# Selecting scale rows on TensorE with one-hot rows instead of gathering them, in a two-layer transformer block

### What does this kernel compute?

```python
def block(x):                         # x: [4, 512, 512] float32
    xn = layernorm(x)
    x = x + attn0(xn) + lora_moe(xn)  # conv (3 taps) -> q, k, v -> block-causal attention (blocks of 128, 16 heads of 64)
                                      # base matmul + top-2 of 8 LoRA experts
    xn = layernorm(x)
    return x + attn1(xn) + gptq_ffn(xn)   # attn1: 32 heads attend to each other within one token

def dequant(qw, qz, sc, g_idx):       # 4-bit weights, W[i,j] = sc[g[i],j] * (wq[i,j] - (zq[g[i],j] + 1))
    return sc[g_idx] * (unpack(qw) - (unpack(qz) + 1.0)[g_idx])

def gptq_ffn(x):
    w_gu = dequant(qweight_gu, qzeros_gu, scales_gu, g_idx_gu)      # [512, 2752], 4 groups
    gate, up = x @ w_gu[:, :1376], x @ w_gu[:, 1376:]
    w_d = dequant(qweight_down, qzeros_down, scales_down, g_idx_down)
    return (silu(gate) * up) @ w_d
```

### What was edited?

The scales of gu are no longer gathered. A table of the four groups' scales is loaded to four sets of four partitions (0, 32, 64, 96), GpSimd compares the group indices with the group numbers to make one-hot rows, and TensorE multiplies one-hot rows by table in six chunks of up to 512 columns, four matmuls each (one for each tile k, of four partitions); ScalarE copies each result from PSUM to gu. Chunks 0 and 1 come ahead of the transposes of x, and chunks 2, 3, 4 and 5 behind the convolution's steps 2, 4, 6 and 7 (of 0 to 11). Only the packed zeros are still gathered, on GpSimd, all four tiles behind the normalisation. VectorE unpacks all four tiles ahead of the odd keys, where each half of a tile waits for the chunks that it reads; nothing of gu is left in the attention steps or in the second layer. The packed weights of all four tiles are loaded earlier, the loads of x are split between the queues of SyncE and ScalarE, and the normalisation and the transposes go tile by tile. The eleven semaphores of the gathers for d become one.

```diff
 def layer0(nc, ctx, at, ps, x, w_conv_in, w_rest_in, bias_f, proj_b, base_b, ident, ident_bf, causal, iota8,
-           w1_in, gu_packed_in, d_packed_in, gu_table, d_table, index_in, keep):
+           w1_in, gu_packed_in, gu_scales, gu_zeros, index_rows, d_packed_in, d_table, index_in, keep):
     x1, idf, w_conv, xin, w1, gu, idx, w1_loaded, w, dpk, sh, bf = (keep[n] for n in "x1 idf w_conv xin w1 gu idx w1_loaded w_rest dpk sh bf".split())
     def sem(name):
...
     sb = at.small
+    CHUNKS = [slice(c, min(c + 512, GU_COLS)) for c in range(0, GU_COLS, 512)]
+    EARLY_CHUNKS = 2
+    CHUNK_AFTER = {2: 2, 4: 3, 6: 4, 7: 5}
     pk, zt = at.row(at.stage + KEYS_AT, (("pk", [P, KD, GU_COLS // 4], U32), ("zt", [P, 2, GU_COLS // 4], U32)))
...
     o, brow2, neg = at.row(at.stage + KEYS_AT + 6 * GU_COLS, (("o", [P, NPAIR, L], F32), ("brow2", [P, D], F32), ("neg", [P, HG * P], BF16)))
+    tab, = at.row(at.stage + 4 * (KD * LC + 3 * L + 2 * NPAIR * L), (("tab", [P, GU_COLS], F32),))
+    ir, near, same, wrapped, chosen = at.row(at.stage + 4 * (KD * LC + 3 * L + 2 * NPAIR * L + 3 * HG * P + 2 * HG * P + NPAIR * L), (
+        ("ir", [P, P], I32), ("near", [P, P], F32), ("same", [P, P], F32), ("wrapped", [P, P], F32), ("chosen", [P, P], F32)))
     idb = sb("idb", [P, P], BF16)
...
-    EARLY = 2
-    S_PREPARED = {5: 2}
-    S_SCALED = {6: (2, 0), 7: (2, 1)}
-    GATHER_AFTER = {1: conv_in[2], 2: rest_in[3], 3: rest_in[4]}
     S_RESIDUAL = 4
...
     def gu_scaled(dve, k, half):
...
         dve.wait_ge(gu_sum, k + 1)
+        dve.wait_ge(chunk_out, KD * (len(CHUNKS) // 2 - 1, len(CHUNKS) - 1)[half] + k + 1)
         v = gu[:, k, c]
...
-    keep["gu_steps"] = (gu_nibbles, gu_turned, gu_split, gu_summed, gu_scaled)
     def mm_bank(use, hg=0):
...
         def packed(k):
...
-        sp.dma_start(sh[:], index_in).then_inc(index_loaded, 16)
-        for t in range(NTC):
+        for t in (0, 2):
             sp.dma_start(xin[0:tile_rows(t), t, :], x[t * P:t * P + tile_rows(t), :]).then_inc(x_in[t], 16)
+        for k in range(KD // 2, KD):
+            sp.dma_start(tab[P // KD * k:P // KD * k + G_GU, :], gu_scales).then_inc(tab_in, 16)
         sp.dma_start(idf[:], ident).then_inc(ident_in, 16)
...
             sp.dma_start(w_conv[:, c], w_conv_in[:, c]).then_inc(conv_in[n], 16)
-            if n <= EARLY:
-                packed(n - 1)
+            packed(n - 1)
         sp.dma_start(bf[:], bias_f).then_inc(const_in, 16)
...
-        for n in range(3):
+        rest(0)
+        rest(1)
+        packed(KD - 1)
+        for n in range(2, len(REST_LOADS)):
             rest(n)
-        rest(3)
-        rest(4)
-        packed(2)
-        rest(5)
-        rest(6)
-        packed(3)
         sp.wait_ge(conv_full, 3)
...
     def on_pool(pool):
+        def choose():
+
+            def step(n, ins):
+                ins.then_inc(choice_chain, 1)
+                pool.wait_ge(choice_chain, n)
+
+            group = sh[:, C_GROUP:C_GROUP + 1].bitcast(F32)
+            pool.wait_ge(rows_in, 16)
+            step(1, pool.tensor_copy(near[:], ir[:]))
+            step(2, pool.tensor_scalar(near[:], near[:], float(-G_GU), float(G_GU - 1), ALU.max, ALU.min))
+            pool.wait_ge(index_loaded, 16)
+            pool.tensor_scalar(same[:], near[:], group, None, ALU.is_equal)
+            step(3, pool.tensor_scalar(wrapped[:], near[:], float(G_GU), group, ALU.add, ALU.is_equal))
+            pool.tensor_tensor(chosen[:], same[:], wrapped[:], ALU.add).then_inc(chosen_ready, 1)
+
         def gather(k):
-            pool.indirect_dma_start(gu[:, k, :], None, gu_table, bass.IndirectOffsetOnAxis(idx[:, k:k + 1], 0)).then_inc(gu_in[k], 16)
+            pool.indirect_dma_start(gu[:, k, GU_COLS:GU_ROW], None, gu_zeros, bass.IndirectOffsetOnAxis(idx[:, k:k + 1], 0)).then_inc(gu_in[k], 16)
...
         pool.wait_ge(mhalf_set, 1)
+        choose()
+        for n, c in enumerate((slice(0, 1), slice(1, NTC))):
+            pool.wait_ge(ve_ready, n + 1)
+            pool.tensor_tensor(rstd[:, c], veps[:, c], mhalf[:, c], ALU.pow).then_inc(rstd_ready, 1)
+        pool.wait_ge(index_ready, 1)
+        for k in range(KD):
+            gather(k)
+        pool.wait_ge(xn_ready, NTC)
         for half in range(2):
...
             pool.wait_ge(kh_zeroed, half + 1)
-        pool.wait_ge(index_ready, 1)
-        gather(0)
-        pool.wait_ge(ve_ready, 1)
-        pool.tensor_tensor(rstd[:], veps[:], mhalf[:], ALU.pow).then_inc(rstd_ready, 1)
-        for k in range(1, KD):
-            if k in GATHER_AFTER:
-                pool.wait_ge(GATHER_AFTER[k], 16)
-            gather(k)
         for s in range(STEPS):
...
         for n in range(D_FIRST):
-            pool.indirect_dma_start(keep["d"][:, n, :], None, d_table, bass.IndirectOffsetOnAxis(idx[:, KD + n:KD + n + 1], 0)).then_inc(keep["d_in"][n], 16)
+            pool.indirect_dma_start(keep["d"][:, n, :], None, d_table, bass.IndirectOffsetOnAxis(idx[:, KD + n:KD + n + 1], 0)).then_inc(keep["d_in"], 16)
         pool.wait_ge(base_read, 1)
         for n in range(D_FIRST, D_SECOND):
-            pool.indirect_dma_start(keep["d"][:, n, :], None, d_table, bass.IndirectOffsetOnAxis(idx[:, KD + n:KD + n + 1], 0)).then_inc(keep["d_in"][n], 16)
+            pool.indirect_dma_start(keep["d"][:, n, :], None, d_table, bass.IndirectOffsetOnAxis(idx[:, KD + n:KD + n + 1], 0)).then_inc(keep["d_in"], 16)
     def on_act(act):
+        def spread_out(n):
+            c = CHUNKS[n]
+            for k in range(KD):
+                act.wait_ge(chunk_full, KD * n + k + 1)
+                act.activation(gu[:, k, c], ps[:, CHOICE[n % 2 if n < EARLY_CHUNKS else 0][k], 0:c.stop - c.start], ACT.Copy).then_inc(chunk_out, 1)
+
         def bias(col, r=slice(0, P)):
...
+        act.dma_start(xin[0:tile_rows(1), 1, :], x[P:P + tile_rows(1), :]).then_inc(x_in[1], 16)
+        act.dma_start(ir[:], index_rows).then_inc(rows_in, 16)
+        act.dma_start(sh[:], index_in).then_inc(index_loaded, 16)
+        for k in range(KD // 2):
+            act.dma_start(tab[P // KD * k:P // KD * k + G_GU, :], gu_scales).then_inc(tab_in, 16)
+        for n in range(EARLY_CHUNKS):
+            spread_out(n)
         for k in range(0, KD, 2):
...
             act.activation(xT[:, k, :], ps[:, XT + k, 0:LC], ACT.Copy).then_inc(xT_act, 1)
+        for n in range(EARLY_CHUNKS, len(CHUNKS)):
+            spread_out(n)
         act.wait_ge(const_in, 16 * N_CONST)
...
     def on_dve(dve):
         def norm():
-            for t in range(NTC):
+            def stats_of(t):
                 dve.wait_ge(x_in[t], 16)
                 dve.bn_stats(stats[0:tile_rows(t), t, :], xin[0:tile_rows(t), t, :]).then_inc(st_done, 1)
+
+            def moments_of(t):
+                dve.wait_ge(st_done, t + 1)
+                carry(dve)
+                dve.bn_aggr(mv[0:tile_rows(t), t, :], stats[0:tile_rows(t), t, :]).then_inc(mv_done, 1)
+
+            def guarded(first, end, n):
+                dve.wait_ge(mv_done, end)
+                dve.tensor_scalar(veps[:, first:end], mv[:, first:end, 1], EPS, None, ALU.add).then_inc(ve_ready, 1)
+
             dve.wait_ge(zeroed, 1)
-            for t in range(NTC):
-                dve.wait_ge(st_done, NTC)
-                carry(dve)
-                dve.bn_aggr(mv[0:tile_rows(t), t, :], stats[0:tile_rows(t), t, :]).then_inc(st_done, 1)
-            dve.wait_ge(st_done, 2 * NTC)
-            dve.tensor_scalar(veps[:], mv[:, :, 1], EPS, None, ALU.add).then_inc(ve_ready, 1)
-            dve.wait_ge(rstd_ready, 1)
+            stats_of(0)
+            stats_of(1)
+            moments_of(0)
+            guarded(0, 1, 1)
+            stats_of(2)
+            moments_of(1)
+            moments_of(2)
+            guarded(1, NTC, 2)
             for t in range(NTC):
                 v = xin[0:tile_rows(t), t, :]
+                dve.wait_ge(rstd_ready, min(t, 1) + 1)
                 dve.tensor_scalar(v, v, mv[0:tile_rows(t), t, 0:1], rstd[0:tile_rows(t), t:t + 1], ALU.subtract, ALU.mult).then_inc(xn_ready, 1)
         def indices():
...
+        norm()
         indices()
-        norm()
         for k in range(1, KD, 2):
...
             dve.tensor_copy(xT[:, k, :], ps[:, XT + k, 0:LC]).then_inc(xT_dve, 1)
-        for k in range(EARLY):
+        def prepared(k):
             gu_nibbles(dve, k)
...
             gu_summed(dve, k)
+
+        prepared(0)
+        gu_scaled(dve, 0, 0)
+        prepared(1)
+        gu_scaled(dve, 0, 1)
+        for k in range(1, KD):
+            if k > 1:
+                prepared(k)
             for half in range(2):
...
                 ROUTER[S_ROUTER.index(s)]()
-            if s in S_PREPARED:
-                gu_nibbles(dve, S_PREPARED[s])
-                gu_turned(dve, S_PREPARED[s])
-                gu_split(dve, S_PREPARED[s])
-                gu_summed(dve, S_PREPARED[s])
-            if s in S_SCALED:
-                gu_scaled(dve, *S_SCALED[s])
         for t in range(NT):
...
```

(59 more changed lines are left out.)

### Where does the old version spend its time?

One profiled execution on the slowest core, in us unless ns is written; L12 is line 12 of the kernel. 1 busy time (PEld: TensorE's weight loads), 2 busy tenths in 40 slices (PEclk: granted clock), 3 DMA queues, 4 the chain that ended last, 5 costly groups with the idle time before them and its releaser, 6 DMA issues.

```text
span 198.4 us, 2971 instructions; the slowest of 8 cores (193.5 to 198.4 us)
## 1 busy us (share of the span) xinstructions
PE 167.1 (84%) x1162; PEld 124.6 (63%) x1162; DVE 116.6 (59%) x207; ACT 55.4 (28%) x149; POOL 67.3 (34%) x64
## 2 busy tenths in 40 slices
PE   0079999249999997698099899999999999999993
PEld 0047887148776573463088774888787778888740
DVE  4631650661668599921835952799947896271622
ACT  2010004104574704312014352567022226120000
POOL 7400200140023454287724794760003092120300
PEclk9999999957999999969959999999999999999998
DMA  3999999999999930039851249683000000000002
GB/s 59 275 297 309 316 293 287 323 328 299 331 266 341 260 101 0 0 92 191 243 131 41 79 130 224 168 215 102 3 3 0 0 0 3 3 3 0 0 0 106
DMA packets 10513, 28.88 MB, mean 146 GB/s; under 512 B 1602, under 2 KB 4930, under 8 KB 9476
## 3 DMA queue, kind: packets, MB, share of 16 engines
q1 hardware_dynamic: 9044, 18.97, 34.1%
q0 software_dynamic: 1456, 9.73, 16.6%
HBM read 26.60 MB, written 2.10 MB: 145 GB/s over the span
## 4 chain that ended last, share of the span: by engine, by line
PE 60%; DMA 11%; DVE 10%; SPq 6%; issue 5%; ACT 4%; POOL 2%; DVEq 0%
PE ps L1177 19%; DMA w_rest<-w_rest_in 11%; PE ps L1184 10%; PE ps L1118 6%; PE ps L1126 3%; PE ps L1137 2%; PE ps L1152 2%; SPq L292 2%; PE ps L655 2%; PE ps L662 2%; DVE mx L512 2%; PE ps L641 2%; PE ps L710 1%; ACT prob L372 1%; PE ps L677 1%
## 5 line engine op out<-in xcount | busy, mean ns | idle before, releaser
L1177 PE MATMUL ps<-xT,gu 128*128 128x256 f32 x176 | 39.3, 379 | 0.0
L1177 PEld LDWEIGHTS ps<-xT,gu 128*128 128x128 f32 x176 | 33.4, 190 | 8.0 <-issue 3.8
L1184 PE MATMUL ps<-d,h 128*128 128x512 f32 x44 | 20.6, 601 | 0.0
L600 PE MATMUL ps<-xT,w_conv 128*128 128x256 f32 x72 | 18.4, 424 | 0.0
L332 POOL TENSOR_TENSOR prob<-prob,rsum 128x512 f32<-128x512 f32 x8 | 8.3, 1038 | 29.4 <-DVE rsum L522 29.4
L600 PEld LDWEIGHTS ps<-xT,w_conv 128*128 128x128 f32 x72 | 15.4, 216 | 2.6
L1118 PE MATMUL ps<-xT,w 128*128 128x256 f32 x64 | 16.2, 417 | 0.5 <-DVE rf L972 0.5
L372 ACT ACTIVATE prob<-ps,nmx 128x128 f32<-128x128 f32 x32 | 11.3, 367 | 17.1 <-DVE nmx L516 17.1
L313 POOL DMA_INDIRECT gu<-gu_table,idx x4 | 5.3, 1329 | 30.3 <-DMA w_rest<-w_rest_in 16.2
L1118 PEld LDWEIGHTS ps<-xT,w 128*128 128x128 f32 x64 | 13.5, 214 | 3.0 <-issue 0.9
L1058 DVE SCALAR_TENSOR_TENSOR gs<-th,ps 128x256 f32<-128x256 f32 x11 | 4.6, 420 | 16.6 <-ACT th L942 16.6
(11 more groups left out here) (138 smaller groups left out, 320.0 us busy)
## 6 DMA issues: line engine op xcount, KB each, us to landing
w<-w_in SPq DMA_DIRECT2D x3, 1024.0 KB, 29.4
w_rest<-w_rest_in SPq DMA_DIRECT2D x5, 512.0 KB, 21.6
w_conv<-w_conv_in SPq DMA_DIRECT2D x4, 576.0 KB, 12.8
qk_dram<-qk SPq DMA_DIRECT2D x8, 192.0 KB, 3.9
qb<-qk_dram SPq DMA_DIRECT2D x6, 256.0 KB, 5.1
kb<-qk_dram SPq DMA_DIRECT2D x6, 256.0 KB, 5.5
pk<-gu_packed_in SPq DMA_DIRECT2D x4, 352.0 KB, 18.4
w_rest<-w_rest_in SPq DMA_DIRECT2D x1, 1024.0 KB, 19.8
```

The lines of the kernel that those rows point to most:

```text
L600: last = pe.matmul(ps[:, CONV[m], 0:L], w_conv[:, c + m * W:c + (m + 1) * W], xT[:, k, j:j + L], start=first, stop=end)
L1177: last = pe.matmul(ps[:, MM + m % 2, up * L:(up + 1) * L], gu_tile(m, k, up), xT[:, k, :], start=(k == 0), stop=(k == KD - 1))
L1184: last = pe.matmul(ps[:, ACC + t, :], h[:, n % NH, t * P:(t + 1) * P], d[:, n, 0:D], start=(n == 0), stop=(n == FT - 1), skip_group_check= ...
```

### What were the times without the change?

| | |
|---|---|
| median of 3 runs | 199.18 us (199.03 to 200.71) |
| profiled execution | 200.22 us |
| span of its slowest core (core 3) | 198.4 us |
| spans of the eight cores | 193.5 to 198.4 us, granted clock 0.948 to 0.974 |
| busy share of that span | TensorE 84%, VectorE 59%, GpSimd 34%, ScalarE 28% |
| DMA | 28.88 MB, of it 9.73 MB on the software queue (the gathers) |

### Faster or slower?

New time over old: 1.0558, so slower.

The changed kernel took 211.73 us (median of 5 runs, 211.69 to 212.17) beside 200.71 us for the kernel before in the same comparison (199.18 in its first three runs): a ratio of 1.0558, 95% interval 1.0494 to 1.0622. A later comparison of the same two kernels gave 1.0537 (1.0463 to 1.0611). In some executions the cores of one die run longer at a lower granted clock; the ratios with an interval leave those executions out, the medians take in all. The profiled execution took 211.69 us; its slowest core, core 3 again, has a span of 209.7 us.

A forecast was written before the change was run, and what follows sets the result against it. The prediction took VectorE, not TensorE, to hold the first 43 us, with the odd keys ending 9 us later and 4 us given back afterwards: 199.2 + 9 - 4 = 204 us, range 198.5 to 209 us.

The forecast's parts named there:

- 9 more for the early stage: First 43 us: the odd keys end near 51.5 us, 9 us later than before, and all behind them shifts.
- 4 given back later: Unpacking no longer done later: 2.5 us given back in the attention steps, 1.5 in the second layer, 4 in all.
- what bounds the stage: First 43 us: VectorE, not TensorE, holds the kernel; the adapter projection waits for the odd keys until 42.56 us.
- 17.6 us of scaling and preparing: VectorE behind the chunk 5 wait: three half scalings, two whole tiles and the odd keys, 4.7 + 12 + 0.9 us.
- when chunk 5 is there: TensorE makes chunk 5 after eight of twelve convolution steps; its copy was expected near 34 us.
- The start of the convolution: TensorE, first stage: the early chunks let the convolution start near 15.5 us.
- Eight convolution steps: TensorE, ahead of chunk 5: eight of the twelve steps take 10.5 us.
- Chunks 2 to 5: TensorE, among the convolution steps: these chunks take about 7.5 us.
- the 2.2 estimated: TensorE: a chunk of four 512-column matmuls, partly overlapping, takes 2.2 us instead of 3.60 one after the other.
- The prediction's way to a faster kernel: Row groups wholly at once: chunk 5 copied by 28 us, odd keys end near 45.5, time 197 us; chance of faster 0.13.
- The prediction's sum of +5: Whole kernel: 9 us later in the early stage, 4 us given back later; 199.2 + 9 - 4 = 204 us.

### Why was the prediction right in direction and wrong in size?

**The main cause.** The change makes the kernel 5.6% slower (211.73 us) mainly because VectorE unpacks all four tiles of gu ahead of the odd keys of the first head group, and 17.2 us of that (36.51 to 53.75, odd keys included) stand behind the copy of chunk 5, TensorE's last chunk of scales. The adapter projection, which waits for these keys, starts 11.3 us later (53.86 instead of 42.56 on the slowest core). With only VectorE's order changed, so that four scalings instead of seven and two preparations stand behind the last chunk, it started at 48.27 and the ratio fell from 1.056 to 1.024. With tiles 2 and 3 back at their old places it started at 45.59; with the gathers of d left out as well, the kernel took 201.92 us, within 0.4% of the kernel before without these gathers, where the changed kernel without them took 209.15.

**The steps that failed.** The prediction was 204 us: 199.2 for the kernel before, 9 more for the early stage, 4 given back later. Two of these terms were wrong. The early stage cost 11.3 us on the slowest core, since chunk 5 was copied at 36.5 us and not at 34. And the 4 us did not reach that core, since it lost them again in the late wait, which the prediction did not have. Besides, the kernel before took 200.71 us in the comparison. These three make about 2.3, 4 and 1.5 of the 7.7 us between prediction and measurement.

**Right: what bounds the stage.** The prediction said that VectorE, not TensorE, holds the stage, and that the odd keys would end near 51.5 us behind 17.6 us of scaling and preparing. They ended at 53.75 behind 17.2: the work was sized rightly, its start was not.

**Wrong in parts: when chunk 5 is there.** The prediction put its copy near 34 us; VectorE went on at 36.5. Three terms were off and partly cancelled, which was luck. The start of the convolution was put at 15.5 and was 17.9: the first two chunks waited for the table until 11.0 us (the one-hot rows were there at 10.6) and then took 3.80 us. Eight convolution steps were put at 10.5 us and took 14.2: the first three alone took 7.19, 18 instructions at 0.40 us each, where later ones take 0.23. The kernel before has such a slow start too: of its 72 instructions 14 ran from 15 to 20 us and 25 from 20 to 25, and its twelve steps took 18.45 us, so eight by their share 12.3. More than 10.5 could have been read there. Chunks 2 to 5 were put at 7.5 us and took 4.5, since one chunk of 512 columns took 1.07 us (25.01 to 26.08) and not the 2.2 estimated: four matmuls in four row groups ran 3.2 times as fast as four through the whole array (3.43 us in the chain of the kernel before). The Trainium skill ("TensorE: Matmul & The Clock Gate", Part 3, Measured speedup vs the span model) gives 3.07 times for four row tiles of 32 rows and 512 columns; the 3.2 of this trace, with four rows each, is close to it. The prediction's way to a faster kernel, row groups wholly at once at 0.9 us a chunk, thus nearly came true in its condition, and the time still went up: the late start and the slow first steps put chunk 5 at 36.5 us, where that way had 28.

**Right on undisturbed cores only: what is given back.** The prediction counted 4 us, 2.5 in the attention steps and 1.5 in the second layer. On the two cores that nothing else disturbs in either kernel it was 3.05 and 1.09, and 3.29 and 0.35. On the slowest core the attention steps took 1.65 us more, the second layer 1.65 less, and nothing was left.

**Missing: the late wait beside the gathers of d.** On three or four cores of one die ScalarE stood idle for up to 6.8 us ahead of its copy of o, the attention's weighted sums. TensorE's signal for these sums came up to 4 us after the end that the rows give them, and ScalarE followed the signal within 0.03 us. Replacing nine gathers by a fill with zeros took these idle times away on all eight cores and brought the changed kernel to 209.15 us beside 202.25 for the kernel before (1.034, of medians and without an interval, instead of 1.056 and 1.054): about 4 us. The kernel before lost 1.4 us by its gathers (200.82 without them); there only two cores show signals late, by 0.5 to 2.0 us. Without gathers the two kernels differ by 8.3 us; with the 2.6 to 3 us by which the gathers cost the changed kernel more, that makes the 11 measured. The prediction's sum of +5 left this term out. The gathers are not enough by themselves: with tiles 2 and 3 back at their old places they were all there, and no core showed the late wait.

**What stays open.** What TensorE does between the rows of its last weighted sums and its signal; why the wait falls on one die, and why it comes with the gathers in one order of VectorE's work and not in another; and whether the transfers or GpSimd's work on them cause it: the fill took both away, and no run separates them. Open is also why the convolution's first steps run slowly.

### What carries over to other kernels?

Moving work off a later stage pays only where the engine that takes it has idle time in that stage; here two tiles of about 6 us of VectorE work each were put ahead of an operation on which TensorE waits, for 4 us given back later. When several pieces wait for one late piece, run first all that does not wait for it: that alone took about 3 points off a loss of 5.6%. Where an engine seems to wait for something that is done, look at when the signal came: a row's end can be modelled. And take the slowest core's result apart against a core that nothing disturbs before giving one cause to the whole difference.

### What did the runs show of the hardware?

- Four float32 matmuls of four rows each, in four row groups and to four PSUM banks, took 1.07 us for 512 columns (behind the convolution's steps); four through the whole array took 3.43.
- After 8.77 us without work TensorE was granted 0.50 of its clock, 1.2 of 2.4 GHz, and 16 instructions took 3.97 us; without idle time before them they were granted 1.00 and took 2.09. The Trainium skill ("TensorE: Matmul & The Clock Gate", What's actually happening) gives the same two levels for an idle and a busy engine; the trace agrees.
- The convolution's first 18 instructions ran at 0.40 us each, later ones at 0.23, while the column of the granted clock shows 1.00 for both. The rows show the pace, not its cause.
- Four copies of a table of four rows (44 KB each), issued behind x from 1.6 to 2.7 us, were all there only at 11.0 us; two tiles of x, 256 KB each, had landed 3.6 and 4.1 us after their issue.
- Beside indirect gathers TensorE's signal for its weighted sums came up to 4.0 us behind the modelled end of their matmuls, on cores of one die at a time: die 0 in the first run of the changed kernel, die 1 in its second run and in the kernel with VectorE's order changed. Without the gathers each signal was within 0.03 us, and so it was with the gathers in the kernel with tiles 2 and 3 late.
